# A one-hot comparison on VectorE: one instruction of two 16-bit tensors, or eight of a tensor and a per-partition scalar

## The chip, the cores and the metric

The kernel runs on one core of a Trainium2 chip (trn2). The metric is the device time of one launch in microseconds (us). Three runs of the kernel before took 4034.48, 4041.18 and 4054.85 us; their median, 4041.18 us, is the time before.

## The reference

Two graph layers over N = 6250 nodes of D = 128 features and E = 206250 directed edges, each residual and after a layer norm and a ReLU. The edges come sorted by their destination `dst`.

```
h = relu(layernorm(x))
y = segment_sum((h @ W_lin @ W_gcn)[src] * norm[:, None], dst) + b_gcn
x = x + relu(layernorm(y) * gamma + beta)             # layer 0
h = relu(layernorm(x))
q, k, v = h @ Wq, edge_attr @ Wk, edge_attr_2 @ Wv    # 4 heads
score = (q[node] * k).sum(head) * DH ** -0.5          # node = edge_index[0] = src
attn = softmax of score over the edges of one node
x = x + segment_sum(v * attn, node) @ Wo + bo         # layer 1 (biases left out here)
```

Layer 1 gathers each edge at its node `src`, but the edges are sorted by `dst`. So the kernel first has to give every edge a place in a table that is grouped by `src`, and to move the edge's row of `edge_attr` and `edge_attr_2` there. That is a counting sort, and the change lies in the part of it that ranks edges of the same group among one another.

## The kernel before, in words

**Groups and steps.** The nodes are cut into STILES = 196 sub-tiles of 32 nodes, and the group of an edge is its sub-tile, `src >> 5`. The 206250 edges lie on 128 partitions, 1612 columns in use. STREAMS = 8 columns, far apart from one another, make one step, so that there are STEPS = 202 steps of 1024 edges.

**The keys.** `front_block` (L516) comes first. On VectorE (DVE) it runs `source_counts` (L344), which shifts `src` right by 5, and copies the result, an f32 tensor `tiles`, into `keys_t`: step by step, eight streams a step, bf16, each key twice side by side (`w`, L360 to L362, four instructions), because `in_pairs` later reads a key in a pair of equal 16-bit values. Its last acts are the one-hot tensor of step 0 (`tile_hots`) and the first rows of every sub-tile in the table (`part_base`, L399).

**The ranking stage.** `scatter_stage` (L617) then runs 202 steps, written out by hand in one list for each engine; the instructions of an engine run in that order. For step i:

- DVE, `rank(i)` (L776): first `hot(i + 1)`, the one-hot tensor of the next step. It waits until the count of step i - 2 is done (`counted`), as there are AMONG = 3 buffers of it, and then `tile_hots` (L392) compares the eight keys of each partition with the ruler 0 to 195: a row of 8 x 196 = 1568 bf16 values of 0 and 1 in `among[(i + 1) % 3]`. Its end raises `hot_ready`.
- PE, `rank(i)` (L941): waits for `hot_ready` and makes four matmuls of 392 columns (L938) of that tensor with a triangular matrix, which add onto four PSUM banks, how many edges of the same sub-tile stand on lower partitions. Each half raises `ranked`.
- DVE again: waits for `ranked` and multiplies the banks with the one-hot tensor. L784 takes the first half in one instruction of 784; L788, L790 and L792 take the second; each half raises `selected`.
- ScalarE (ACT), `sums(i)`: adds up the products of each stream (L692, seven instructions), which gives the edge's place in the table; L695 turns the eight places into integers and raises `places_ready`.
- PE, `count(i)` (L953): after `selected`, four matmuls with the complementary matrix bring the banks to the counts after this step; the last raises `counted`.
- GpSimd (POOL), `scatter_rows` (L595): for each of the eight columns an indirect DMA (L613) that writes 128 rows from `ring` to their places in the table. In this stage POOL does so for steps 0 to 113, and between them gathers keys (L764), where it waits for PE's group sums. The other steps' rows are sent later, by the stages behind.
- SP loads the rows of the edges into `ring` (three buffers), as the scatters free them.

**What stands between.** The same lists carry layer 0's other work, at fixed steps: on DVE the second half's rows (after step 0, with a copy from one partition to a row), node keys (L796 and on), lists of groups (`group_lists`, L467, steps 6 to 9), the layer norm, degree one-hots (L847), a split into three bf16 parts, and from step 47 on `edge_hots` (L902, L905) and sums of PSUM banks (L911). ACT evacuates the group sums from PSUM (L731), PE makes those group sums (L1024) and the aggregation of layer 0 (L1043). Some 30 us after the last rank the stage ends, and the layers follow; they use neither `keys_t` nor `among`.

The order on PE, for step i, is written out as follows; what DVE's one-hot tensor of step i has to be ready for is the first line.

```
for i in range(STEPS):
    rank(i)
    for j in late(degree_batches, i): degrees(j)
    for j in late(hots, i): groups(j)
    group_sums(i)
    count(i)
    for j in early(degree_batches, i): degrees(j)
    for t in features_of(i): features(t)
    start_sums(i)
    for j in early(hots, i): groups(j)
```

Of the kernel before, what the change touches and what calls it, by code (L numbers as in the profile page):

```python
# [20 lines left out]
F32 = mybir.dt.float32  # L21
I32 = mybir.dt.int32
BF16 = mybir.dt.bfloat16
F16 = mybir.dt.float16
ALU = mybir.AluOpType
# [3 lines left out]
P = 128  # L29
# [12 lines left out]
STILES = -(-N // SN)  # L42
# [20 lines left out]
PAD_KEY = P * P - 1  # L63
# [12 lines left out]
STREAMS = 8  # L76
KRING = 3
STEPS = -(-USED // STREAMS)
# [3 lines left out]
LANES_BANK = LANES // RANK_BANKS  # L82
# [40 lines left out]
AMONG = 3  # L123
# [15 lines left out]
def stream(s):  # L139

    return s * (STEPS - 1) + max(s - SHORT, 0), STEPS - (s < SHORT)
# [73 lines left out]
def in_pairs(ap, n):  # L215

    return ap.rearrange("p c (a w) -> p c a w", a=1).to_broadcast([P, ap.shape[1], n // 2, 2])
# [126 lines left out]
def source_counts(nc, m, dve, c):  # L344


    whole, tiles = m["whole"], m["tiles"]
    c(dve.tensor_scalar(whole, m["raw"]["src"][:, :], SN_BITS + LO_BITS, None, ALU.arith_shift_right))
    for w in range(2):
        last = dve.tensor_copy(m["his"][:, :, w], whole)  # L350
# [4 lines left out]
    for w in range(2):  # L355
        last = dve.tensor_copy(m["los"][:, :, w], whole)
    c(last)
    c(dve.memset(m["keys_t"][:, STEPS - 1, :, :], float(PAD_KEY)))
    for first, end in ((0, SHORT), (SHORT, STREAMS)):
        at, n = stream(first)  # L360
        for w in range(2):
            dve.tensor_copy(m["keys_t"][:, 0:n, first:end, w], tiles[:, at:at + (end - first) * n].rearrange("p (s i) -> p i s", i=n))  # L362
        dve.tensor_copy(m["sources"][:, 0:n, first:end], m["raw"]["src"][:, at:at + (end - first) * n].rearrange("p (s i) -> p i s", i=n))

    for q in range(STREAMS):
        first, n = stream(q)
        k = q % 2
        need(dve, m["src_hot_read"], q - 1)
        for hot_n, key, wide in (("hot_hi", "his", HIS), ("hot_lo", "los", LOS)):
            last = dve.tensor_tensor(m[hot_n][k][:, 0:n, :].rearrange("p c (l w) -> p c l w", w=2),  # L370
                                     m["iota_l"][:, 0:wide].rearrange("p (a l w) -> p a l w", a=1, w=2).to_broadcast([P, n, wide // 2, 2]),
                                     in_pairs(m[key][:, first:first + n, :], wide), ALU.is_equal)
# [18 lines left out]

def tile_hots(m, dve, i):  # L392

    dve.tensor_tensor(m["among"][i % AMONG].rearrange("p (s t w) -> p s t w", s=STREAMS, w=2),
                      m["ruler"][:, :].rearrange("p (a t w) -> p a t w", a=1, w=2).to_broadcast([P, STREAMS, STILES // 2, 2]),
                      in_pairs(m["keys_t"][:, i, :, :], STILES), ALU.is_equal).then_inc(m["hot_ready"], 1)


def part_base(m, dve, c, part):  # L399
# [116 lines left out]
def front_block(nc, m):  # L516

    with nc.Block() as block:
# [8 lines left out]
        @block.vector  # L527
        def _(dve):
            c = Chain(dve, m["dve_chain"])
            dve.wait_ge(m["consts"], 1)  # L530
            dve.wait_ge(m["src_loaded"], 32)
            source_counts(nc, m, dve, c)
            m["chain_at"] = c.n
# [83 lines left out]
def scatter_stage(nc, m):  # L617
# [149 lines left out]
    def vector(dve):  # L767
# [4 lines left out]
        def hot(i):  # L772
            need(dve, m["counted"], i - (AMONG - 1))
            tile_hots(m, dve, i)
# [1304 lines left out]
def gnn_kernel(nc, x, src, dst, kv, W_lin, W_gcn, b_gcn, gamma, beta, Wq, bq, Wk, bk, Wv, bv, Wo, bo, out):  # L2079
    m = dict(x=x, kv=kv, out=out, keys={"dst": dst, "src": src})  # L2080
# [9 lines left out]
    with ExitStack() as whole:  # L2090
        def place(stack, name, shape, dt=F32):
            return stack.enter_context(nc.sbuf_tensor(name, shape, dt))
# [18 lines left out]
        with ExitStack() as front:  # L2111
# [5 lines left out]
            with ExitStack() as sorting:  # L2117
                for name, shape, dt in (
                        ("before", [P, P], F32), ("before_b", [P, P], BF16), ("not_before", [P, P], BF16), ("ident_b", [P, P], BF16), ("ident_h", [P, P], F16),
                        ("w12", [P, D], F32),  # L2120
                        ("same", [P, STREAMS // 2, HG], F32), ("delta", [HM, HIS], F32),
                        
                        ("row_base", [P, STREAMS, STILES], F32), ("keys_t", [P, STEPS, STREAMS, 2], BF16), ("place_f", [P, 2, STREAMS], F32), ("second_row", [P, LANES_BANK], F32), ("many_s", [P, 2], F32),
                        ("among_all", [P, AMONG, LANES], BF16), ("ruler", [P, STILES], BF16), ("ruler_w", [P, HC, GW], F16), ("pad_keys", [P, 2], F16),
                        ("cnt", [P, 64], F32), ("flag_in", [P, 3], F32), ("over", [1, 2], F32),
                        ("starts", [P, KEY_BATCHES], I32), ("key_rows", [P, KEY_RING, 2 * P], F16), ("edge_keys", [P, 2, 2 * P, 2], F16), ("iota_l", [P, P], F16),
                        ("of_tile", [P, 2], F32),
                        ("tab", [P, RING, GC, 2], I32), ("row_st", [P, 2, SC], I32), ("pair_st", [P, 2, SC, 2], I32),
                        ("parts", [P, NT, 3, D], BF16)):
                    m[name] = place(sorting, name, shape, dt)  # L2130
# [20 lines left out]
                at = 2 * STREAMS * HIS * LOS  # L2151
# [8 lines left out]
                at = 6 * STILES  # L2160
# [18 lines left out]
                at = 5 * COLS + max(PART_EXTRA)  # L2179
# [5 lines left out]
                at = 2 * COLS  # L2185
# [10 lines left out]
                at = 5 * NGD  # L2196
# [67 lines left out]
```

## Time and profile before

| | |
|---|---|
| time, median of three runs | 4041.18 us (4034.48 to 4054.85) |
| the profiled execution | 4047.66 us |
| its span, first to last instruction | 4045.7 us |
| instructions | 63593 |
| mean granted clock of TensorE | 0.828 of full speed |
| the chain that ended last, by engine | PE 50%, unnamed 20%, ACT 10%, DVE 10%, issue 8% |
| DMA | 751 MB, mean 186 GB/s |

The profile is that of one execution; its span is what the trace's times refer to, and the profiled execution's own time lies 2 us above it. Engines are PE (TensorE matmuls), PEld (TensorE weight loads, beside PE), DVE (VectorE), ACT (ScalarE), POOL (GpSimd) and SP (SyncE). A line such as L394 is that of the kernel. "a <- b" in a list of instructions is output and inputs by the program's names; in a list of waits it is who waited, and what came last before it went on. Some names are those of the first use of a memory that is shared: `bank` is any PSUM bank, `row_base` stands for the products of the selects and `work` for scratch. "remote" is a releaser that the profile does not name. The share of busy time is an average over all stages.

### The profile page before, as it was taken

The numbers are of one execution on the slowest core, as the hardware profiler recorded it, in microseconds if no ns is written. First come the engines' busy times: TensorE is split into PE (matmuls) and PEld (weight loads), VectorE is DVE, ScalarE is ACT, GpSimd is POOL, SyncE is SP. The second block draws the span as 40 slices with busy tenths as digits, with TensorE's granted clock in tenths as the row PEclk, the third lists the DMA queues.
The fourth block names the chain that finished last, engine by engine and source line by source line (L and its number), as shares of the span: only waits on it lengthen the run. The fifth ranks groups of instructions, "written<-read, shape, count | busy, mean of one in ns | idle before, by whom it ended". The sixth has DMA issues, their size and how long they took to land.

```text
span 4045.7 us, 63593 instructions
## 1 busy us (share of the span) xinstructions
PE 2778.1 (69%) x20446; PEld 1991.9 (49%) x20446; DVE 2396.5 (59%) x4644; ACT 1877.1 (46%) x6123; POOL 1931.1 (48%) x1876
## 2 busy tenths in 40 slices
PE   4343465364756656565608662999999999999998
PEld 2112342142433334333305341777777777788887
DVE  7574687364656546455518880455554555688886
ACT  0232346253645545455407451454554444566663
POOL 5785606535354354453570376566766676100000
PEclk8555666687888878787759775999999999999999
DMA  3655413434343343433460596999999999777771
GB/s 118 192 166 155 139 35 101 147 101 132 93 136 106 104 136 97 135 114 105 124 190 1 148 283 208 323 335 338 349 333 325 339 327 333 237 222 222 222 222 34
DMA packets 551790, 751.01 MB, mean 186 GB/s; under 512 B 192170, under 2 KB 427774, under 8 KB 551466
## 3 DMA queue, kind: packets, MB, share of 16 engines
q1 hardware_dynamic: 422426, 439.00, 36.8%
q0 software_dynamic: 96160, 291.60, 19.5%
q10 hardware_dynamic: 32880, 16.39, 1.4%
q8 instruction: 167, 2.74, 0.3%
q14 instruction: 157, 1.29, 0.1%
HBM read 500.16 MB, written 246.06 MB: 184 GB/s over the span
## 4 chain that ended last, share of the span: by engine, by line
PE 50%; another core or an unknown queue 20%; ACT 10%; DVE 10%; issue 8%; DMA 0%; DVEq 0%; ACTq 0%; SPq 0%
PE bank L1620 9%; PE bank L1647 8%; PE bank L1043 8%; PE bank L1629 5%; PE bank L1024 5%; PE bank L938 4%; PE bank L1638 4%; ACT row_base L692 3%; ACT work L731 3%; PE bank L1614 2%; DVE parts L847 2%; ACT kT L1675 1%; PE bank L985 1%; ACT ex L1691 1%
## 5 line engine op out<-in xcount | busy, mean ns | idle before, releaser
L613 POOL DMA_INDIRECT table_s<-ring,place x1612 | 1739.9, 1079 | 872.9 <-issue 447.0
L1024 PE MATMUL bank<-xres 128*128 128x98 bf16 x3136 | 264.1, 220 | 685.3 <-ACT work L731 450.6
L731 ACT CAST work<-bank 128x392 bf16<-128x392 f32 x784 | 360.0, 499 | 798.6 <-remote 564.5
L692 ACT ACTIVATE row_base<-row_base 128x196 f32<-128x196 f32 x1414 | 495.8, 355 | 195.7 <-DVE row_base L784 146.2
L784 DVE TENSOR_TENSOR row_base<-bank,among_all 128x784 f32<-128x784 f32 x202 | 196.5, 973 | 653.6 <-remote 365.5
L1024 PEld LDWEIGHTS bank<-xres 128*128 128x128 bf16 x3136 | 183.3, 103 | 778.2 <-ACT work L731 507.1
L1043 PE MATMUL bank<-parts,work 128*128 128x384 bf16 x2401 | 507.6, 371 | 0.0
L1682 ACT COPY exT<-bank 128x384 f32<-128x384 f32 x596 | 269.2, 483 | 464.6 <-PE bank L1638 205.5
L1620 PE MATMUL bank<-kT,G 128*128 128x512 f32 (+2 forms) x1192 | 477.5, 509 | 8.0 <-ACT kT L1675 7.3
L1647 PE MATMUL bank<-kv_rows,exT 128*128 128x129 f32 x3576 | 477.4, 280 | 1.7 <-ACT exT L1682 1.6
L1647 PEld LDWEIGHTS bank<-kv_rows,exT 128*128 128x128 f32 x3576 | 441.4, 196 | 3.4 <-ACT exT L1682 3.0
L1723 DVE TENSOR_REDUCE gmax<-bank 128x1 f32<-128x384 f32 (+1 forms) x400 | 301.4, 754 | 235.6 <-PE bank L1620 148.6
L1675 ACT COPY kT<-bank 128x384 f32<-128x384 f32 x596 | 275.4, 485 | 178.9 <-PE bank L1629 171.2
L1043 PEld LDWEIGHTS bank<-parts,work 128*128 128x128 bf16 x2401 | 255.9, 110 | 184.5 <-issue 81.1
L1629 PE MATMUL bank<-ident,kv_rows 128*128 128x128 f32 x1788 | 300.9, 281 | 60.5 <-ACT exT L1682 32.3
L764 POOL DMA_INDIRECT key_rows<-table_k,starts x25 | 27.7, 1108 | 631.6 <-PE bank L1024 523.8
L902 DVE TENSOR_TENSOR xres<-iota_l,edge_keys 128x2048 bf16<-128x2048 f16 x196 | 239.7, 1223 | 110.7 <-remote 61.7
L1100 DVE SCALAR_TENSOR_TENSOR place<-kv_rows,iota_h 128x768 bf16<-128x768 f32 (+1 forms) x392 | 296.1, 755 | 14.7 <-DMA kv_rows<-table_s 14.0
L1629 PEld LDWEIGHTS bank<-ident,kv_rows 128*128 128x128 f32 x1788 | 212.5, 142 | 166.1 <-issue 87.6
L1691 ACT ACTIVATE ex<-bank,shift 128x384 f32<-128x384 f32 (+1 forms) x400 | 293.0, 733 | 0.0
L938 PE MATMUL bank<-among_all,not_before 128*128 128x392 bf16 x808 | 202.4, 372 | 114.8 <-DVE row_base L784 65.8
L692 ACT ACTIVATION_READ_ACCUMULATOR row_base<-row_base 128x1 f32 x1414 | 268.2, 190 | 0.0
(299 smaller groups left out, 4090.4 us busy)
## 6 DMA issues: line engine op xcount, KB each, us to landing
kv_rows<-table_s SPq DMA_DIRECT2D x196, 816.0 KB
ring<-in_kv SPq DMA_DIRECT2D x278, 512.0 KB
kv_rows<-table_s SPq DMA_DIRECT2D x204, 408.0 KB, 4.0
ring<-in_kv POOLq DMA_DIRECT2D x124, 512.0 KB
table_s<-ring,place POOLq DMA_INDIRECT x1612
G<-G_dram SPq DMA_DIRECT2D x400, 64.0 KB
G_dram<-gst ACTq DMA_DIRECT2D x50, 256.0 KB
x_dram<-xres ACTq DMA_DIRECT2D x5, 640.0 KB
```

Source lines behind the costliest of these rows:

```text
L613: pool.indirect_dma_start(out=m["table_s"], out_offset=bass.IndirectOffsetOnAxis(ap=m["place"][0:n, i, k:k + 1], axis=0), in_=m["ring"][0: ...
L692: last = nc.scalar.activation(at, at, ACT.Identity, accum_out=m["place_f"][:, i % 2, h * STREAMS // 2 + k:h * STREAMS // 2 + k + 1])
L731: nc.scalar.copy(m["blocks"][:, t % 2, :, at:at + 4 * GN].rearrange("p h (g w) -> p g h w", w=GN), m["bank"][4 + e % 2][:, 0:4 * GW].rearr ...
L938: return pe.matmul(m["banks"][:, b, 0:LANES_BANK], weights[:, :], m["among"][i % AMONG][:, b * LANES_BANK:(b + 1) * LANES_BANK], start=Fal ...
L1024: last = pe.matmul(m["bank"][4 + e % 2][:, g * GW:(g + 1) * GW], m["hot_l"][:, k, x * 4 + g, :], m["hot_w"][:, k, x * 4 + g, :], start=(g ...
L1043: last = pe.matmul(out, m["blocks"][:, t % 2, h, :], m["parts"][:, h, :, :].rearrange("p k d -> p (k d)"), start=False, stop=(h == TILES - 1))
L1620: last = pe.matmul(out[:, first:end], m["G"][:, ring(n, GSLOTS), :], keys[:, first:end], start=False, stop=True, skip_group_check=True)
L1629: last = pe.transpose(turned[e % TURNS][:, j * P:(j + 1) * P], m["kv_rows"][:, slot(n) + h, j, 0:D], m["ident"][:, :])
L1647: last = pe.matmul(out, m["exT"][:, of, j * P:(j + 1) * P], m["kv_rows"][:, slot(n) + h, j, D:D + VW], start=(h == 0 and j == 0), stop=(h ...
L1675: nc.scalar.copy(m["kT"][:, of, :], turned[e % TURNS][:, 0:SGE]).then_inc(m["copied"], 1)
L1691: nc.scalar.activation(m["ex"][:, :, :].rearrange("p h e -> p (h e)")[:, of * SGE:(of + wide) * SGE], of_scores(n), ACT.Exp, bias=m["shift ...
L1723: dve.tensor_reduce(gmax, of_scores(n), AX_X, ALU.max).then_inc(m["reduced"], 1)
```

## The change

`keys_t` becomes an f32 tensor of [128, STEPS, 8], each key once, so that the two conversions for each of the two groups of streams (L362, four instructions) become one for each (two). `tile_hots` becomes eight instructions: for each stream k a `tensor_scalar` that compares the ruler, 128 x 196 bf16, with one f32 value per partition, the key `keys_t[:, i, k]`, and writes the 196 values of that stream. The output, its type and place stay as they were; the eighth instruction raises `hot_ready`. The pad keys of the last step are set in the new shape. Nothing else changes: no wait, no buffer count, no order.

```
--- before.py
+++ after.py
@@ -355,11 +355,10 @@
     for w in range(2):
         last = dve.tensor_copy(m["los"][:, :, w], whole)
     c(last)
-    c(dve.memset(m["keys_t"][:, STEPS - 1, :, :], float(PAD_KEY)))
+    c(dve.memset(m["keys_t"][:, STEPS - 1, :], float(PAD_KEY)))
     for first, end in ((0, SHORT), (SHORT, STREAMS)):
         at, n = stream(first)
-        for w in range(2):
-            dve.tensor_copy(m["keys_t"][:, 0:n, first:end, w], tiles[:, at:at + (end - first) * n].rearrange("p (s i) -> p i s", i=n))
+        dve.tensor_copy(m["keys_t"][:, 0:n, first:end], tiles[:, at:at + (end - first) * n].rearrange("p (s i) -> p i s", i=n))
         dve.tensor_copy(m["sources"][:, 0:n, first:end], m["raw"]["src"][:, at:at + (end - first) * n].rearrange("p (s i) -> p i s", i=n))
 
     for q in range(STREAMS):
@@ -391,9 +390,9 @@
 
 def tile_hots(m, dve, i):
 
-    dve.tensor_tensor(m["among"][i % AMONG].rearrange("p (s t w) -> p s t w", s=STREAMS, w=2),
-                      m["ruler"][:, :].rearrange("p (a t w) -> p a t w", a=1, w=2).to_broadcast([P, STREAMS, STILES // 2, 2]),
-                      in_pairs(m["keys_t"][:, i, :, :], STILES), ALU.is_equal).then_inc(m["hot_ready"], 1)
+    for k in range(STREAMS):
+        last = dve.tensor_scalar(m["among"][i % AMONG][:, k * STILES:(k + 1) * STILES], m["ruler"][:, :], m["keys_t"][:, i, k:k + 1], None, ALU.is_equal)
+    last.then_inc(m["hot_ready"], 1)
 
 
 def part_base(m, dve, c, part):
@@ -2120,7 +2119,7 @@
                         ("w12", [P, D], F32),
                         ("same", [P, STREAMS // 2, HG], F32), ("delta", [HM, HIS], F32),
                         
-                        ("row_base", [P, STREAMS, STILES], F32), ("keys_t", [P, STEPS, STREAMS, 2], BF16), ("place_f", [P, 2, STREAMS], F32), ("second_row", [P, LANES_BANK], F32), ("many_s", [P, 2], F32),
+                        ("row_base", [P, STREAMS, STILES], F32), ("keys_t", [P, STEPS, STREAMS], F32), ("place_f", [P, 2, STREAMS], F32), ("second_row", [P, LANES_BANK], F32), ("many_s", [P, 2], F32),
                         ("among_all", [P, AMONG, LANES], BF16), ("ruler", [P, STILES], BF16), ("ruler_w", [P, HC, GW], F16), ("pad_keys", [P, 2], F16),
                         ("cnt", [P, 64], F32), ("flag_in", [P, 3], F32), ("over", [1, 2], F32),
                         ("starts", [P, KEY_BATCHES], I32), ("key_rows", [P, KEY_RING, 2 * P], F16), ("edge_keys", [P, 2, 2 * P, 2], F16), ("iota_l", [P, P], F16),
```

## Rows read from the trace of the kernel before

**Rows 1.** The page, busy time of each engine, share of the span, instructions.
```profile
PE 2778.1 (69%) x20446; PEld 1991.9 (49%) x20446; DVE 2396.5 (59%) x4644; ACT 1877.1 (46%) x6123; POOL 1931.1 (48%) x1876
```

**Rows 2.** Instructions on the tile among_all: duration min/median/max in ns, first and last start.
```profile
L394 DVE TENSOR_TENSOR among_all<-ruler,keys_t x202: 955/970/978, 57.8 to 2242.8; 128x1568 bf16<-128x1568 bf16 x101
```

**Rows 3.** Windows of the ranking stage: us, busy of PE, PEld, DVE, ACT, POOL; PEclk, DMA.
```profile
57.00:270.00 213.00, 83.94 (x316) 36.55 (x317) 148.28 (x267) 52.80 (x278) 137.85 (x116) 0.53 0.54 159
...
270.00:620.00 350.00, 174.93 (x1870) 112.06 (x1866) 227.28 (x344) 110.81 (x531) 157.76 (x142) 0.63 0.37 114
...
620.00:680.00 60.00, 29.99 (x150) 12.88 (x149) 55.40 (x80) 46.21 (x139) 47.39 (x26) 0.62 0.29 89
...
680.00:2166.00 1486.00, 828.56 (x6031) 494.98 (x6029) 756.62 (x1198) 683.08 (x2748) 717.84 (x679) 0.78 0.39 120
...
2166.00:2260.00 94.00, 84.80 (x704) 53.19 (x705) 81.58 (x132) 76.75 (x310) 0.00 (x0) 1.00 0.00 1
```

**Rows 4.** Groups of DVE by form: count, busy us, mean ns, idle before.
```profile
L784 DVE TENSOR_TENSOR row_base<-bank,among_all 128x784 f32<-128x784 f32 x202 | 196.5, 973 | 653.6 <-remote 365.5 <-PE bank L938 138.2 <-ACT row_base L692 108.0
...
L788 DVE TENSOR_TENSOR row_base<-bank,among_all 128x392 f32<-128x392 f32 x202 | 112.6, 557 | 20.1 <-remote 18.9 <-issue 0.5 <-ACT row_base L692 0.4
...
L790 DVE TENSOR_TENSOR row_base<-bank,among_all 128x196 f32<-128x196 f32 x202 | 71.2, 353 | 0.0
...
L354 DVE TENSOR_SCALAR parts<-parts 128x1616 int32<-128x1616 int32 x1 | 1.0, 1002 | 0.0
...
L477 DVE TENSOR_SCALAR at_si<-work 128x196 int32<-128x196 f32 x2 | 0.7, 374 | 0.0
...
L331 DVE TENSOR_SCALAR work<-work 128x196 int32<-128x196 int32 x2 | 0.5, 262 | 0.1
...
L490 DVE TENSOR_SCALAR work<-parts,work,before 128x174 f32<-128x174 f32 x1 | 0.4, 372 | 1.1 <-DVE work L489 1.1
...
L489 DVE TENSOR_SCALAR work<-parts,work 128x174 f32<-128x174 f32 x1 | 0.3, 311 | 1.1 <-DVE work L488 1.1
...
L510 DVE TENSOR_SCALAR many_s<-work 128x1 f32<-128x1 f32 x2 | 0.3, 154 | 1.8 <-remote 1.8
```

**Rows 5.** Waits of the stage, 57 to 2260 us: total, times, longest.
```profile
ACT work L731 <- remote: 564.5, 93, 65.0
...
POOL key_rows L764 <- PE bank L1024: 523.8, 21, 31.6
...
PE bank L1024 <- ACT work L731: 450.6, 187, 69.5
```

**Rows 6.** Timeline of DVE: start, duration in us, instruction.
```profile
102.83 0.97 DVE L394 TENSOR_TENSOR among_all<-ruler,keys_t 128x1568 bf16<-128x1568 bf16 x1
...
103.72 0.97 DVE L784 TENSOR_TENSOR row_base<-bank,among_all 128x784 f32<-128x784 f32 x1
...
105.08 0.35 DVE L790 TENSOR_TENSOR row_base<-bank,among_all 128x196 f32<-128x196 f32 x1
...
105.35 0.35 DVE L792 SCALAR_TENSOR_TENSOR row_base<-bank,among_all 128x196 f32<-128x196 f32 x1
```

**Rows 7.** Timeline of DVE and POOL near 127 us.
```profile
127.12 0.97 POOL L613 DMA_INDIRECT table_s<-ring,place  x1 [0.30 <-issue]
...
127.21 0.26 DVE L331 TENSOR_SCALAR work<-work 128x196 int32<-128x196 int32 x1
...
127.80 0.35 DVE L333 TENSOR_SCALAR work<-work 128x196 f32<-128x196 f32 x1
```

**Rows 8.** Timeline of DVE and POOL near 1002 us.
```profile
1001.98 0.97 DVE L394 TENSOR_TENSOR among_all<-ruler,keys_t 128x1568 bf16<-128x1568 bf16 x1
...
1002.32 1.47 POOL L613 DMA_INDIRECT table_s<-ring,place  x1 [0.30 <-issue]
```

**Rows 9.** Group of POOL's scatters in the stage, 57 to 2260 us.
```profile
L613 POOL DMA_INDIRECT table_s<-ring,place x936 | 1032.7, 1103 | 352.2 <-issue 282.1 <-ACT place L695 69.5 <-DMA ring<-sources 0.3
```

**Rows 10.** Instructions of L362: duration min/median/max in ns.
```profile
L362 DVE CAST keys_t<-parts x4: 843/850/861, 15.6 to 18.6; 128x804 bf16<-128x804 f32 x2, 128x808 bf16<-128x808 f32 x2
```

More of the change, by code:

```diff
@@ L357, in source_counts @@
     c(last)
-    c(dve.memset(m["keys_t"][:, STEPS - 1, :, :], float(PAD_KEY)))
+    c(dve.memset(m["keys_t"][:, STEPS - 1, :], float(PAD_KEY)))
     for first, end in ((0, SHORT), (SHORT, STREAMS)):
         at, n = stream(first)
-        for w in range(2):
-            dve.tensor_copy(m["keys_t"][:, 0:n, first:end, w], tiles[:, at:at + (end - first) * n].rearrange("p (s i) -> p i s", i=n))
+        dve.tensor_copy(m["keys_t"][:, 0:n, first:end], tiles[:, at:at + (end - first) * n].rearrange("p (s i) -> p i s", i=n))
         dve.tensor_copy(m["sources"][:, 0:n, first:end], m["raw"]["src"][:, at:at + (end - first) * n].rearrange("p (s i) -> p i s", i=n))
@@ L392, in tile_hots @@
 def tile_hots(m, dve, i):
-    dve.tensor_tensor(m["among"][i % AMONG].rearrange("p (s t w) -> p s t w", s=STREAMS, w=2),
-                      m["ruler"][:, :].rearrange("p (a t w) -> p a t w", a=1, w=2).to_broadcast([P, STREAMS, STILES // 2, 2]),
-                      in_pairs(m["keys_t"][:, i, :, :], STILES), ALU.is_equal).then_inc(m["hot_ready"], 1)
+    for k in range(STREAMS):
+        last = dve.tensor_scalar(m["among"][i % AMONG][:, k * STILES:(k + 1) * STILES], m["ruler"][:, :], m["keys_t"][:, i, k:k + 1], None, ALU.is_equal)
+    last.then_inc(m["hot_ready"], 1)
 def part_base(m, dve, c, part):
@@ L2121, in gnn_kernel @@
                         ("same", [P, STREAMS // 2, HG], F32), ("delta", [HM, HIS], F32),
-                        ("row_base", [P, STREAMS, STILES], F32), ("keys_t", [P, STEPS, STREAMS, 2], BF16), ("place_f", [P, 2, STREAMS], F32), ("second_row", [P, LANES_BANK], F32), ("many_s", [P, 2], F32),
+                        ("row_base", [P, STREAMS, STILES], F32), ("keys_t", [P, STEPS, STREAMS], F32), ("place_f", [P, 2, STREAMS], F32), ("second_row", [P, LANES_BANK], F32), ("many_s", [P, 2], F32),
                         ("among_all", [P, AMONG, LANES], BF16), ("ruler", [P, STILES], BF16), ("ruler_w", [P, HC, GW], F16), ("pad_keys", [P, 2], F16),
```

## The prediction

> **What bounds the kernel now.** I read the page's busy times first [rows 1]: no engine is above 69% of the span of 4045.7 us, so none bounds all of it, and the price of a VectorE (DVE) edit depends on where it stands. The edited line, L394, runs 202 times, from 57.8 to 2242.8 us [rows 2], so I cut that stage into five stretches [rows 3]. DVE is busy 148 of 213 us at first, 227 of 350 in the second, 55 of 60 in the third, only 757 of 1486 in the long fourth, 82 of 94 in the last. What it waits for I read from the groups of DVE instructions: the select at L784, which follows the comparison on DVE, stands idle 654 us before it, 366 for something the profile cannot name ("remote"), 138 for PE, 108 for ACT [rows 4]. In the table of waits of the stage, ACT's evacuation L731 waits 564 us and PE's L1024 waits 451 us for L731 [rows 5]. PE and ACT carry most of the stage, and DVE carries the stretches in which it hardly stands still.
>
> **What the change costs on DVE.** Now one instruction of 1568 elements takes 970 ns [rows 2]. In the timeline the next one begins 0.89 us after it (102.83 to 103.72) though its record lasts 0.97 [rows 6]: 0.08 us overlap, so it costs 0.89 us. After the change there are eight of 196 elements, and only the eighth raises the semaphore for which PE waits: 1414 more DVE instructions in all, no DMA and nothing on the queues of SP and POOL.
>
> No row has such an instruction, so I build it from TENSOR_SCALAR rows [rows 4]. L354 (1616 elements of 32 bits) takes 1002 ns and L331 (196) 262: 740 ns for 1420 elements, 0.52 ns each, and 160 ns fixed. A scalar read from a column adds 61 ns: L490 (174 elements, two columns) 372 against L489 (174, one column) 311; and 311 is 160 + 91 + 60. For the element time there are two ends.
> - Slow end: 0.52 ns as in L331. 262 + 61 - 80 overlap = 243 ns, eight make 1.94 us, **+1.05 us** a step.
> - Fast end: none. L510, one element, takes 154; 154 + 61 - 80 = 135, eight make 1.08, **+0.19 us**. If the column's 61 ns were hidden as well, eight of 74 ns make 0.59, a gain of 0.30; no row excludes it outright.
>
> Between them I take 51 ns of elements, an estimate: L394 shows that 16-bit operands halve the time per element (970 less 160 over 1568 is 0.52 with two tensors read, where L788 less L790, f32, is 204 over 196, 1.04), L331 shows that an instruction with one tensor halves it at 32 bits too, and this instruction would have both. 160 + 51 + 61 - 80 = 192, eight make 1.53 us, **+0.64 us** a step. The Trainium skill, "VectorE: DVE Perf Modes", section on the perf-mode tier table, lists four elements a cycle for tensor_scalar on 16-bit data in SBUF and two for tensor_tensor; by its clock of 0.96 GHz the 196 elements are an estimated 51 ns too, and the sum the same. No row of this trace shows four.
>
> **The neighbour POOL.** While POOL issues its scatters, small one-tensor instructions are sometimes held up: L333, 196 elements, takes 0.35 us beside an L613 where L331 took 0.26 [rows 7], and of the two L477, 196 elements too, with a mean of 374, the other took 0.49 if one took 0.26 [rows 4]. L394 is not held (955 to 978 ns, [rows 2]); it is POOL that pays, an L613 of 1.47 us in place of 0.97 beside it [rows 8]. The eight last 1.5 us, a little over one L613 and its pause (0.97 + 0.30, [rows 7]); at 0.09 to 0.23 us a hit I add **0.2 us** in the 101 of 202 steps that have an L613 within them, counted in the timeline of all 936 of the stage [rows 9]. POOL's own delay I cost at nothing: it stands idle in this stage waiting for PE at L764, 524 us [rows 5]. If that cover went, scatters would come late, and the loads of the next rows with them.
>
> **What of it reaches the end.** I took the waits of the stage from the code and the times from the trace, let every instruction start when the last of what it waits for ends, kept the lag it shows today behind that, and lengthened L394 by 0.64 (0.84 beside POOL). The end of the stage moves by 27.2 us: 13.7 by 267 us, 3.1 more by 615, 4.5 more by 688, 1.6 more by 2005, 4.3 to the end. By hand: up to 270 us, L784 follows L394 without idle time in 15 of 19 steps (one of them, at 103.72, in [rows 6]), and 15 x 0.84 is 12.6. In the fourth stretch it does so in 43 of 135 steps, but in runs of one to four, and the next wait for PE or ACT (mean 365.5 / 31, 12 us, for the largest kind) swallows them. If each step paid, it would be 202 x 0.64 + 101 x 0.2 = 149 us.
>
> Before the stage the change drops two of the four conversions at L362 [rows 10]: 850 ns less some 0.1 overlap, in a stretch where DVE goes without a pause: -1.5 us. The sum is +25.7. The profiled execution lasts 4047.7 us with what lies around its span, so 4073.4 there; the median of the runs shown, 4041.2, is 6.5 below it, so **4067 us** (+0.64%).
>
> **Rivals.**
> 1. *Not slower: the small instructions cost little beyond their elements.* Place: the start of each of the eight. If the fixed part is hidden but for 66 ns and the column is free, eight make 8 x (51 + 66) = 0.94 us, +0.05 a step: 1.9 us on the path in proportion to the 18.1 below, less 1.5: 4042. It decides up to +0.48 a step, 0.17 us for each of the eight: there the path grows by 18.1 less 1.5, still within 0.5%. For it: 196 elements at 1.04 ns are 204, and L790 and the instruction after it start 0.27 apart (105.08 to 105.35), 66 ns beyond the elements [rows 6]. Against it: the 61 ns of a column were paid in full in L490. The Trainium skill, "VectorE: DVE Perf Modes", section on the TRN2 errata, gives 58 cycles plus the elements over the mode's factor: by that estimate 8 x (58 + 49) = 856 cycles against 58 + 784 = 842 today, a wash, and 4040 us (the front's 1.5 less). The formula gives L331 58 + 98 cycles, 163 ns, where the trace has 262; the row decides.
> 2. *Two elements a cycle only*, so that the change does not do what its form suggests: +1.05 (+0.2) a step, 62.7 on the path, less 1.5: 4102. For it: no row has DVE faster than 0.52 ns an element.
> 3. *Every step pays*: 149 - 1.5, 4189. Against it: 757 of 1486 us busy in the fourth stretch.
> 4. *Each small instruction waits for a whole L613.* It would get two of the eight into each 0.30 us pause: four periods of 1.27, some +4.2 us in 101 steps, 197 on the path: 4237. Against it: L331 ran its plain 0.26 us inside an L613 [rows 7]. The Trainium skill, "SBUF — State Buffer", section on who interferes with whom, states such a lock between GpSimd and two-port DVE instructions for the whole of an instruction; in this trace the longest hold-up of a 196-element one is 0.23 us.
>
> **Chances.** Forecast with +0.5 to +0.9 us a step and most absorbed: 0.55 (4058 to 4086; about three quarters of it above the bound). Rival 1: 0.20. Rival 2: 0.13. Rival 3: 0.05. Rival 4: 0.03. Faster by any way, as with the hidden column (-0.30 a step moves the end by 6.3 us, 4033 with the front) or POOL freed from L394's hold: 0.04. A measurement of this kernel can tell some 0.5%, 20 us, from no change. Slower by more: 0.42 + 0.13 + 0.05 + 0.03 = 0.63; within: 0.13 of the forecast + 0.19 of rival 1 = 0.32; faster by more: 0.05. The range leaves out rivals 3 and 4, the faster cases and the upper half of rival 2: 4037 to 4103. The forecast alone spans 4058 to 4086.
>
> **What would show it.** The new line's group: 1616 instructions with a mean near 270 ns (rival 2: 320; rival 1: under 200), starts near 0.19 us apart, some of 0.35 to 0.5 only while POOL works. L784's idle time, 654 us today, near 530. The last of the comparison near 2269 instead of 2242.8 us; the time from there to the end unchanged. L613 beside the eight shorter than 1.47. Wrong I would be if L784's idle time stayed and the stage still grew by 100 us, or if PE's unnamed waits moved by more than DVE's.

## The result, and the profile after

The kernel after takes 4098.18 us (median of ten runs, 4083.97 to 4114.61), the kernel before in the same set of runs 4044.53 (ten runs, 4015.39 to 4064.99). The ratio is 1.0144, 95% interval 1.0112 to 1.0177: slower by 1.4%, where 0.64% was forecast. Two further sets of runs, each on one chip, gave 1.0307 and 1.0278 for the same pair (below). Runs of one kernel on one chip can fall into two groups a few per cent apart, so a ratio with an interval compares the faster ones of both kernels; where all runs but one are in the slower group, as in the first run of experiment 1 and with the dummies behind of experiment 6, the medians of all runs stand without an interval, and the traces of these two and of the second run of experiment 1 are of slower ones.

The page, busy time of each engine, against [rows 1], and one of its two queues of instruction loads (8 KB each, 157 in before):

```profile
PE 2786.5 (68%) x20446; PEld 1990.1 (49%) x20446; DVE 2506.1 (61%) x6056; ACT 1878.1 (46%) x6123; POOL 1914.1 (47%) x1876
...
q14 instruction: 168, 1.38, 0.1%
```

1412 more records on DVE and 110 us more busy time; PE, ACT and POOL do what they did. The new line by its tile, and the conversions left at L361, against [rows 2, 10]:

```profile
L394 DVE TENSOR_SCALAR among_all<-ruler,keys_t x1616: 251/267/459, 56.2 to 2291.3; 128x196 bf16<-128x196 bf16 x180
...
L361 DVE COPY keys_t<-parts x2: 839/841/843, 15.6 to 17.1; 128x804 f32<-128x804 f32 x1, 128x808 f32<-128x808 f32 x1
```

The first one-hot starts at 56.2 us instead of 57.8: the front gave its 1.6 us. The last step's comparison starts 47.2 us later (its first instruction at 2290.0, its eighth at 2291.3, where the one started at 2242.8), and the span grew by 45.8 (4045.7 to 4091.5). So all of the loss lies in the ranking stage, none behind it.

Timeline of DVE (start, duration): a step without a POOL scatter beside it, one beside scatters near 102 us, and one near 1001 us with POOL shown, against [rows 6, 8]:

```profile
2199.63 1.52 DVE L394 TENSOR_SCALAR among_all<-ruler,keys_t 128x196 bf16<-128x196 bf16 x8
2201.07 0.97 DVE L783 TENSOR_TENSOR row_base<-bank,among_all 128x784 f32<-128x784 f32 x1
...
101.71 1.55 DVE L394 TENSOR_SCALAR among_all<-ruler,keys_t 128x196 bf16<-128x196 bf16 x8
103.19 0.96 DVE L783 TENSOR_TENSOR row_base<-bank,among_all 128x784 f32<-128x784 f32 x1
...
1001.00 1.58 DVE L394 TENSOR_SCALAR among_all<-ruler,keys_t 128x196 bf16<-128x196 bf16 x8
1001.36 0.98 POOL L612 DMA_INDIRECT table_s<-ring,place  x1 [0.30 <-issue]
1002.50 0.96 DVE L783 TENSOR_TENSOR row_base<-bank,among_all 128x784 f32<-128x784 f32 x1
```

From the first of the eight to the select is 1.44 us alone and 1.48 and 1.50 beside scatters, where the one instruction took 0.89. Over the steps in which the select follows without idle time it is 1.44 us in 75 without a scatter beside the eight and 1.48 in 33 with one (up to 1.67): +0.56 and +0.60 us a step. That is less than the +0.64 and +0.84 of the forecast. The scatter beside the eight keeps its 0.98 us; beside L394 of before it took 1.47. Of the scatters that had no other two-tensor work in SBUF beside them, 51 of 85 took over 1.15 us beside the one comparison of before, and 4 of 115 beside the eight.

So the price on DVE was no larger than forecast, and yet the stage grew by nearly twice as much. The groups of the select and of POOL, idle time before them, against [rows 4, 5, 9]:

```profile
L783 DVE TENSOR_TENSOR row_base<-bank,among_all 128x784 f32<-128x784 f32 x202 | 196.4, 972 | 609.4 <-remote 489.1 <-PE bank L937 59.9 <-ACT row_base L691 57.1
...
L612 POOL DMA_INDIRECT table_s<-ring,place x936 | 1009.1, 1078 | 361.4 <-issue 281.0 <-ACT place L694 80.0 <-DMA ring<-sources 0.3
L763 POOL DMA_INDIRECT key_rows<-table_k,starts x25 | 27.1, 1086 | 681.1 <-PE bank L1023 476.9 <-DVE starts L869 108.4 <-PE bank L1014 94.6
```

DVE's select waits 44 us less in all, but for what the profile cannot name it waits 124 us more (489.1 against 365.5). And POOL waits for PE before its key gathers 476.9 + 94.6 = 571.5 us, where it was 523.8 [rows 5]: 47.7 more, about what the stage grew. POOL's scatters themselves are as many and hardly shorter. Windows of the stage, against [rows 3]:

```profile
56.00:270.00 214.00, 75.12 (x228) 31.22 (x228) 145.30 (x375) 48.50 (x257) 136.91 (x120) 0.52 0.56 165
270.00:620.00 350.00, 180.35 (x1930) 115.59 (x1931) 250.47 (x532) 110.41 (x525) 155.22 (x138) 0.63 0.36 110
620.00:680.00 60.00, 30.46 (x139) 11.95 (x136) 56.09 (x138) 44.27 (x154) 42.14 (x25) 0.59 0.28 87
680.00:2200.00 1520.00, 825.31 (x5986) 489.70 (x5986) 827.43 (x2132) 681.17 (x2716) 702.42 (x681) 0.77 0.38 118
2200.00:2300.00 100.00, 88.80 (x741) 54.50 (x740) 99.89 (x259) 82.10 (x330) 0.00 (x0) 1.00 0.01 1
```

Step by step, the start of the comparison lies behind that of before by -1.6 us at step 1, 5.7 at step 45 (about 620 us), 4.7 at step 55, 20.9 at step 102, 47.6 at step 144 and 47.2 at the last step. The stretch up to 620 us, where DVE hardly stands still, cost 7 us; the long fourth one, where it is half idle, cost 42.

**What the fourth stretch is made of.** It alternates. POOL scatters 24 or 32 times in a row (104 times in its last run), then waits about 25 us for PE before the next key gather. Two neighbouring windows of after, the first with POOL scattering, the second with POOL waiting (busy time of PE, PEld, DVE, ACT, POOL), and the select that ends the first:

```profile
942.30:969.00 26.70, 0.00 (x0) 0.00 (x0) 0.00 (x0) 2.16 (x13) 16.70 (x18) 0.52 0.64 194
969.00:999.00 30.00, 27.00 (x205) 16.31 (x205) 27.99 (x71) 24.01 (x99) 0.00 (x0) 0.92 0.07 17
...
969.11 0.97 DVE L783 TENSOR_TENSOR row_base<-bank,among_all 128x784 f32<-128x784 f32 x1 [33.49 <-remote]
```

For 26.7 us PE and DVE start nothing at all; the mean granted clock is 0.52, close to the lower level of 1.2 GHz; POOL scatters 18 times. Then, with POOL at rest, PE, DVE and ACT are 80 to 93% busy, at a mean granted clock of 0.92. The select waits for ranks whose matmuls the profile records 29 us earlier: in these stretches PE's semaphores rise long after the recorded end of the matmul (here 28 to 29 us after; in the trace of before, at 1238 us, 8 to 17; in POOL's waiting stretches 0.01). PE is held, and with it all. Cut at POOL's pauses of over 3 us, the trace of before has 100 steps from 757 to 2280 us in stretches with POOL at rest (681 us), and 47 in those with POOL at work (842 us).

### The profile page after: what moved, and what is told of

It reads as the page before. It is cut to its first block, busy times and chain, and to the rows that moved or that the text cites. A ratio compares the mean times of both kernels' runs of the same rounds, so it can differ in the third digit from the quotient of the medians.

```text
span 4091.5 us, 65005 instructions
## 1 busy us (share of the span) xinstructions
PE 2786.5 (68%) x20446; PEld 1990.1 (49%) x20446; DVE 2506.1 (61%) x6056; ACT 1878.1 (46%) x6123; POOL 1914.1 (47%) x1876
## 4 chain that ended last, share of the span: by engine, by line
PE 51%; another core or an unknown queue 17%; DVE 12%; issue 9%; ACT 8%; DMA 0%; DVEq 0%; SPq 0%; ACTq 0%
PE bank L1619 9%; PE bank L1042 9%; PE bank L1646 9%; PE bank L1628 5%; PE bank L1023 5%; PE bank L1637 4%; PE bank L937 4%; ACT work L730 3%; ACT row_base L691 3%; DVE parts L846 2%; PE bank L1613 2%; DVE among_all L394 1%; DVE row_base L783 1%; ACT kT L1674 1%
## 5 line engine op out<-in xcount | busy, mean ns | idle before, releaser
L612 POOL DMA_INDIRECT table_s<-ring,place x1612 | 1717.6, 1065 | 888.3 <-issue 444.1
L783 DVE TENSOR_TENSOR row_base<-bank,among_all 128x784 f32<-128x784 f32 x202 | 196.4, 972 | 609.4 <-remote 489.1
L763 POOL DMA_INDIRECT key_rows<-table_k,starts x25 | 27.1, 1086 | 681.1 <-PE bank L1023 476.9
L394 DVE TENSOR_SCALAR among_all<-ruler,keys_t 128x196 bf16<-128x196 bf16 x1616 | 312.9, 278 | 2.1 <-issue 1.1
L937 PE MATMUL bank<-among_all,not_before 128*128 128x392 bf16 x808 | 206.7, 379 | 126.5 <-DVE row_base L783 79.4
```

The source lines that it names most:

```text
L394: last = dve.tensor_scalar(m["among"][i % AMONG][:, k * STILES:(k + 1) * STILES], m["ruler"][:, :], m["keys_t"][:, i, k:k + 1], None, ALU. ...
L612: pool.indirect_dma_start(out=m["table_s"], out_offset=bass.IndirectOffsetOnAxis(ap=m["place"][0:n, i, k:k + 1], axis=0), in_=m["ring"][0: ...
L937: return pe.matmul(m["banks"][:, b, 0:LANES_BANK], weights[:, :], m["among"][i % AMONG][:, b * LANES_BANK:(b + 1) * LANES_BANK], start=Fal ...
```

## The experiments

Theory A: the stage alternates, and in the stretches in which POOL waits every step pays DVE's extra time in full. Theory B: 1414 more instructions have to be loaded; what costs is their count. Theory C: the prediction's, waits swallow most. Theory D came after the first four runs: only time that is not two-tensor work costs. There were three sets of runs (second to fourth, the first being that of the result), each on one chip: experiments 1 (first run), 2, 3 and the first of 4 in the second set, 1 (second run), 8, the dummies behind and a run of after in the fourth, the others in the third. Each kernel was timed in five rounds against the kernel before on its chip, but for the last.

**1. DVE's time alone, twice.** The comparison of five streams is made once more, into scratch.

```diff
 def tile_hots(m, dve, i):
+    dve.tensor_tensor(m["dump"][:, i % 2, :]..., m["ruler"]..., in_pairs(m["keys_t"][:, i, 0:5, :], STILES), ALU.is_equal)
     dve.tensor_tensor(m["among"][i % AMONG]...
```

> The kernel before, with a sixth-tenths-of-a-microsecond piece of work ahead of each comparison: the comparison of the first five streams (980 elements) once more, into a scratch tile. By the rows of before it costs 160 + 510 - 80 = 0.59 us of VectorE a step, about what the eight small instructions cost more than the one (0.55 to 0.61 us in the trace of after), with 202 instructions more instead of 1414. Theory A (the ranking stage alternates between stretches in which POOL scatters and stretches in which POOL waits at its key gather for PE; in the second kind every step pays VectorE's extra time in full): 35 to 65 us over before, and POOL's idle time before the gather up by about 45 us. Theory B (what costs is not time but 1414 more instructions, which need 11 more loads of 8 KB of code): under 10 us. Theory C (the prediction's: waits swallow most of it): about 22 us.

> The kernel before with 0.59 us more of two-tensor work ahead of each comparison, the same kernel as e1_dve_time, now beside the kernel after on one chip. Theory A (VectorE's time ahead of the select is what costs, whatever the kind): like the kernel after on this chip, ratio over 1.008. Theory D (two-tensor work of this length costs nothing): again 0.985 to 1.002 while after stands over 1.01. If after too lies near 1.00 on this chip, the first result was the chip's.

Measured: 3954.12 against 3983.38 us (medians of 12 and 23 runs, no interval), 0.7% less; and in the fourth set 1.0007 (0.9958 to 1.0056), where the kernel after stood at 1.0278. DVE is 111 us busier by the page of the second run (2507.5 against 2396.5), as much as in after, and in sum it costs nothing. Theory A's forecast of the time, 35 to 65 us over before, falls; its price for a step while POOL waits does not, as the split by POOL's stretches shows (after experiment 8).

**2. The count of instructions alone.** Seven waits on a satisfied semaphore.

```diff
 def tile_hots(m, dve, i):
+    for _ in range(7):
+        dve.wait_ge(m["consts"], 1)
     dve.tensor_tensor(m["among"][i % AMONG]...
```

> The kernel before, with seven waits on a semaphore that is long satisfied ahead of each comparison: 1414 more instructions on VectorE's queue, as in after, with hardly any work. A wait takes some 0.02 us in the trace of before, so seven take 0.14 us a step if they are not hidden. Theory A: 0 to 15 us over before. Theory B (code loading): 40 us or more, with some 11 more instruction transfers in the table of DMA queues. Theory C: 0 to 5 us.

Measured: 0.9997 (0.9963 to 1.0031). The program kept 795 of them as instructions of their own, which is 6 more loads of 8 KB (queue q14, from 157; after has 168). At theory B's price, 54 us for 11 loads, they would have cost 29 us; the interval ends at 12. B falls, as far as half of the instructions can tell.

**3. Three more of the eight.**

```diff
+    for k in range(3):
+        dve.tensor_scalar(m["dump"][:, i % 2, k * STILES:(k + 1) * STILES], m["ruler"][:, :], m["keys_t"][:, i, k:k + 1], None, ALU.is_equal)
     for k in range(STREAMS):
         last = dve.tensor_scalar(m["among"][i % AMONG]...
```

> The kernel after, with the comparison of three of the eight streams made twice (the second time into a scratch tile): 3 x 0.18 = 0.54 us of VectorE a step more, 606 instructions. Theory A: another 35 to 65 us, 90 to 120 over before, and it falls again into POOL's idle time before the key gather. Theory B: 606 of 1414 instructions, 20 to 25 us more than after. Theory C: some 20 us more than after.

Measured: 1.0173 (1.0131 to 1.0216), 69 us over before and not the 90 to 120 of theory A. After itself was not run in this set, and its cost differs from set to set, so between B and C this run doesn't choose. The sum that theory A gave is not reached; what a step at rest costs in it comes below.

**4. The place in the queue.** In the kernel after, and then in the kernel before, the next step's comparison moves behind this step's selects.

```diff
         def rank(i):
-            if i < STEPS - 1:
-                hot(i + 1)
             for h in range(2):
                 ...
+            if i < STEPS - 1:
+                hot(i + 1)
```

> The kernel after, with the eight instructions for the next step moved behind the selects of this step instead of ahead of them. Theory A, in its first form (in POOL's waiting stretches the loop runs PE, select, PE, and the comparison stands in it because it is queued ahead of the select): the eight go beside PE's count and group sums, and the time falls to that of before or below, 4000 to 4050 us. Theory A, in its second form (in these stretches VectorE itself is full, so that its order does not matter): 4080 to 4110 us as in after. Theory C says nothing of it beyond a fall of at most 25 us.

> The kernel before (one instruction of two tensors), with the comparison for the next step moved behind the selects of this step, as the run of after with its eight moved was 5.2% faster than before. If the place in the queue is all, this one is as fast or faster by what the eight cost, 3750 to 3820 us on a chip where before takes 3983 (ratio 0.94 to 0.96). If the gain needs the short instructions (a two-tensor instruction holds a scatter of POOL up from 0.97 to 1.47 us, the short ones do not), it gains much less: ratio 0.97 to 1.00.

Measured: after, moved: 0.9485 (0.9424 to 0.9546; the median of all six runs is 3814.65 us), far below the 4000 to 4050 us of theory A's first form. Before, moved: 3676.41 us, 0.9394 (0.9359 to 0.9429). The gain exceeds all that the comparison takes of DVE: 202 steps of 0.89 us are 180 us, and the moved kernel of before gained 237 (3913.39 less 3676.41). It doesn't need the short instructions; with them it is 0.9 points smaller, though in another set. The page of the moved kernel of before, the steps 55 to 144 in its window, and POOL's wait for PE:

```profile
PE 2751.8 (76%) x20446; PEld 1974.4 (54%) x20446; DVE 2391.5 (66%) x4644; ACT 1879.8 (52%) x6123; POOL 2043.4 (56%) x1876
...
704.00:1455.00 751.00, 522.46 (x3989) 314.34 (x3990) 497.38 (x791) 451.59 (x1805) 503.15 (x426) 0.88 0.49 151
...
POOL key_rows L764 <- PE bank L1024: 163.7, 12, 30.0
```

The same steps in before and in after:

```profile
768.00:1660.00 892.00, 545.30 (x3997) 326.81 (x3997) 498.55 (x790) 450.31 (x1805) 409.32 (x382) 0.81 0.37 114
```

```profile
775.00:1690.00 915.00, 546.22 (x3993) 324.75 (x3990) 545.76 (x1412) 450.41 (x1803) 396.12 (x382) 0.79 0.36 111
```

The work is the same, 498 us of DVE and 450 of ACT; 141 us of standing still are gone, and POOL waits 164 us instead of 524. After has 47 us more DVE work than before in these steps, and 23 us more time.

**5. The form.** The kernel before with its comparison cut into eight two-tensor instructions.

```diff
-    dve.tensor_tensor(m["among"][i % AMONG]..., in_pairs(m["keys_t"][:, i, :, :], STILES), ALU.is_equal).then_inc(m["hot_ready"], 1)
+    for k in range(STREAMS):
+        last = dve.tensor_tensor(m["among"][i % AMONG][:, k * STILES:(k + 1) * STILES]..., in_pairs(m["keys_t"][:, i, k:k + 1, :], STILES), ALU.is_equal)
+    last.then_inc(m["hot_ready"], 1)
```

> The kernel before, with its comparison cut into eight instructions of two 16-bit tensors, 196 elements each. Counted from the rows of before, each costs 160 + 102 - 80 = 182 ns, so VectorE has the same extra time as in after (+0.57 us a step) and the same number of instructions; only the kind of instruction differs. Theory A (VectorE's time a step is what costs): as after, ratio 1.010 to 1.018. Theory D (the extra time costs only as far as it does not come with two-tensor work beside POOL's scatters; the run with 0.59 us more of two-tensor work was 0.7% faster than before): ratio 0.985 to 1.003.

Measured: 1.0223 (1.0165 to 1.0280). Theory D falls: two-tensor work costs as well, once it comes in eight pieces. After itself stood at 1.0307 in this set, so by these ratios most of its cost comes without the 32-bit scalar.

```profile
L395 DVE TENSOR_TENSOR among_all<-ruler,keys_t x1616: 241/251/310, 57.8 to 2222.2; 128x196 bf16<-128x196 bf16 x180
```

**6. Three short dummies, ahead and behind.** On the kernel before, three scalar comparisons into scratch: first ahead of the comparison, then behind the selects.

```diff
 def tile_hots(m, dve, i):
+    for k in range(3):
+        dve.tensor_scalar(m["dump"][:, i % 2, k * STILES:(k + 1) * STILES], m["ruler"][:, :], m["ones"][:, k:k + 1], None, ALU.is_equal)
     dve.tensor_tensor(m["among"][i % AMONG]...
```

> The kernel before, with three of the short instructions of after (196 16-bit values and a 32-bit scalar per partition, into a scratch tile) ahead of each comparison: 3 x 0.18 = 0.54 us of VectorE a step more, in the kind that after uses; the comparison itself stays. Theory A: ratio 1.009 to 1.016. Theory D: the same, 1.005 to 1.016, against 0.993 for the same time in a two-tensor instruction. If neither time nor kind counts beside the way in which the steps fall against POOL's scatters: within 0.99 to 1.00 as with the two-tensor one.

> The kernel before, with three short scalar comparisons into a scratch tile, 0.54 us a step, behind the selects instead of ahead of the comparison (there they cost 1.7%). If the loop from PE's ranks over the select to PE's count is what a step's time consists of, work behind the select stands beside PE's work: ratio 0.995 to 1.008. If VectorE's time counts wherever it stands: 1.010 to 1.020.

Measured: ahead 1.0174 (1.0121 to 1.0228); behind 3874.04 against 3918.38 us (medians of 12 and 23 runs, no interval), 1.1% less than before. The same 0.54 us a step costs 1.7% in one place and gains in another, below the band that either theory gave. DVE's total alone does not set the stage.

**7. The kernel after again.**

> The kernel after, unchanged, so that it stands beside the others on one chip. All theories: ratio 1.010 to 1.018 as first measured. If it lies near 1.00 here, the cost depends on the chip and not on the kernel alone.

> The kernel after, unchanged, as the yardstick on this chip: 1.014 on one chip so far, 1.031 on another. Both theories: 1.010 to 1.035.

Measured: 1.0307 (1.0268 to 1.0346) and 1.0278 (1.0222 to 1.0333), about twice the 1.4% of the first set. The median of before in the four sets was 4044.53, 3983.38, 3913.39 and 3918.38 us; after took 4098.18, 4034.86 and 4018.78 in the first, third and fourth. Part of that may be one stall. Steps 45 to 55 in the windows of before (first set), of after (first and fourth set), of the kernel with seven waits, which is as fast as before, and of the second run of experiment 1:

```profile
626.00:768.00 142.00, 49.22 (x273) 24.32 (x271) 69.86 (x90) 59.30 (x190) 105.93 (x84) 0.62 0.51 155
```

```profile
632.00:775.00 143.00, 48.57 (x269) 23.98 (x270) 75.69 (x162) 59.23 (x190) 104.34 (x84) 0.58 0.50 154
```

```profile
627.00:763.00 136.00, 47.04 (x270) 23.29 (x270) 74.80 (x159) 59.01 (x190) 104.33 (x84) 0.60 0.52 162
```

```profile
621.00:696.00 75.00, 44.73 (x281) 23.26 (x281) 69.44 (x90) 60.19 (x193) 63.66 (x38) 0.70 0.37 116
```

```profile
607.00:693.00 86.00, 47.22 (x270) 23.39 (x270) 74.63 (x98) 59.11 (x190) 71.98 (x47) 0.64 0.40 124
```

The same ten steps with the same work take 75 to 86 us or 136 to 143: in the second kind one hold of PE of 37 to 53 us stands in them, while POOL scatters 84 times instead of 38 to 47. All four traces of after (with experiment 8) have it, at 135 to 143 us, and so have the eight two-tensor instructions and the three more of the eight, at 142: every kernel whose whole comparison comes in eight pieces ahead of the select. All other variants lack it, at 75 to 91 us. Before had it in the first set; in the others no trace of it was taken. If it lacks it there, that is 60 of the 100 to 120 us; this is argued, not shown.

**8. The prices.** Series of instructions ahead of the first one-hot tensor.

```diff
+    for n, count in ((98, 6), (196, 6), (392, 6), (784, 4), (1568, 2)):
+        for k in range(count):
+            last = dve.tensor_scalar(flat[:, k * n:(k + 1) * n], wide[:, 0:n], key[:, k:k + 1], None, ALU.is_equal)
+        c(last)
...
     tile_hots(m, dve, 0)
```

> The kernel after, with series of instructions ahead of its first one-hot tensor, into buffers not yet in use, to read their prices: a 16-bit tensor and a 32-bit scalar per partition at 98, 196, 392, 784 and 1568 elements; the scalar as a constant; the same with 32-bit tensors; two 16-bit tensors. The prediction's terms: 0.26 ns an element (four a cycle) and 141 ns beside it, so starts 192 ns apart at 196 elements, 243 at 392, 345 at 784. Its slow end: 0.52 ns an element, 243 ns apart at 196 elements, 345 at 392. With a constant scalar 61 ns less.

Groups of DVE by form (L390: 16-bit tensor and scalar column; L393: constant scalar; L397: 32-bit; L401: two tensors); mean ns of one after the busy us:

```profile
L401 DVE TENSOR_TENSOR among_all<-parts 128x784 bf16<-128x784 f16 x4 | 2.0, 561 | 0.0
L390 DVE TENSOR_SCALAR among_all<-parts,keys_t 128x392 bf16<-128x392 f16 x6 | 1.5, 316 | 0.0
L397 DVE TENSOR_SCALAR row_base<-parts,keys_t 128x196 f32<-128x196 f32 x6 | 1.5, 314 | 0.0
L390 DVE TENSOR_SCALAR among_all<-parts,keys_t 128x784 bf16<-128x784 f16 x4 | 1.4, 420 | 0.0
L390 DVE TENSOR_SCALAR among_all<-parts,keys_t 128x196 bf16<-128x196 f16 x6 | 1.2, 266 | 0.0
L401 DVE TENSOR_TENSOR among_all<-parts 128x196 bf16<-128x196 f16 x6 | 1.1, 254 | 0.0
L390 DVE TENSOR_SCALAR among_all<-parts,keys_t 128x98 bf16<-128x98 f16 x6 | 1.0, 242 | 0.0
L393 DVE TENSOR_SCALAR among_all<-parts 128x196 bf16<-128x196 f16 x6 | 0.8, 205 | 0.0
```

Twice the elements add 24, 50 and 104 ns: 0.26 ns an element. By the starts in the trace they follow one another at 154, 180, 231 and 334 ns, the constant scalar at 120, two tensors at 171 for 196 and 479 for 784. So 180 is 69 fixed + 60 for the column + 51 of elements.

**The sum over all traces.** For each trace: the time from the select of step 45 to that of the last step; of it, the gaps of PE of over 4 us between one recorded matmul and the next, summed from the trace; and what is left.

| kernel | steps 45 to 201, us | PE's gaps over 4 us | rest |
|---|---|---|---|
| before (first set) | 1624 | 504 | 1120 |
| after (first, third, fourth set) | 1666, 1622, 1625 | 543, 518, 522 | 1123, 1104, 1104 |
| seven waits | 1564 | 431 | 1133 |
| long dummy ahead, two sets | 1551, 1575 | 416, 449 | 1135, 1126 |
| three short dummies ahead | 1580 | 450 | 1130 |
| eight two-tensor | 1617 | 483 | 1133 |
| three more of the eight | 1609 | 466 | 1142 |
| three short dummies behind | 1365 | 348 | 1017 |
| after, moved | 1331 | 182 | 1149 |
| before, moved | 1232 | 128 | 1104 |

But for the dummies behind the selects, the rest lies between 1104 and 1149 us whatever DVE has to do; what differs is how long PE stands still. In the first set the change added 42 us to these steps, 39 of them in PE's gaps.

That the rest stays level is a balance, though, and no sign that DVE's time is free. The same steps, split by what POOL does (at rest are its pauses of over 3 us; a step belongs where its select starts; one execution each):

| kernel | DVE ahead of the select, us a step over before | POOL at work: us, steps | POOL at rest: us, steps | us a step at rest |
|---|---|---|---|---|
| before (first set) | 0 | 972, 57 | 652, 99 | 6.6 |
| seven waits | 0 | 984, 67 | 579, 89 | 6.5 |
| eight two-tensor | 0.48 | 963, 64 | 654, 92 | 7.1 |
| three short dummies ahead | 0.54 | 968, 73 | 612, 83 | 7.4 |
| after, first set | 0.56 | 951, 54 | 714, 102 | 7.0 |
| after, third set | 0.56 | 959, 64 | 663, 92 | 7.2 |
| after, fourth set | 0.56 | 955, 64 | 670, 92 | 7.3 |
| long dummy ahead, second set | 0.58 | 976, 73 | 575, 83 | 6.9 |
| long dummy ahead, fourth set | 0.58 | 974, 71 | 601, 85 | 7.1 |
| three more of the eight | 1.10 | 963, 74 | 646, 82 | 7.9 |
| after, moved | | 1100, 124 | 231, 32 | 7.2 |
| before, moved | | 1071, 132 | 162, 24 | 6.7 |

While POOL is at rest, a step does pay DVE's extra time: 6.5 to 6.6 us without it, 6.9 to 7.4 with 0.48 to 0.58 us more ahead of the select, 7.9 with 1.10 more, and the long instruction pays like the short ones. (Without PE's gaps over 4 us in them the same steps take 5.9 to 6.0, 6.2 to 6.7 and 7.2.) While POOL works, with the comparison ahead of the select, the time is nearly fixed (951 to 984 us) and the number of steps that get done is not: 54 to 74 of the 156. Those that are left over follow at rest, at about 7 us each. In the first set the 99 steps at rest became 0.42 us dearer (42 us) and three more were left for it (21 us), against 21 us less with POOL at work: the 42 in all. The long dummy pays at rest as well, but 71 to 73 of its steps get done beside the scatters, where seven waits had 67 and after 54 to 64. The moved kernels gain by this number, 124 and 132; a step of theirs at rest is no cheaper.

## Why the prediction held and where it failed

- *The price on DVE* held: 1.44 us a step against 1.53 forecast without POOL, 1.48 against 1.73 beside it. The element time that no row of before showed, four a cycle, is what the Trainium skill, "VectorE: DVE Perf Modes", section on the perf-mode tier table, lists, and experiment 8 agrees (0.26 ns). The column's 61 ns was measured as 60; the fixed part less overlap as 69, not 80. Rival 2 needed two elements a cycle: refuted, and that its 4102 us lies near the result is chance. Rival 1 put the starts 117 ns apart and held up to 171; they are 180. The Trainium skill's formula, "VectorE: DVE Perf Modes", section on the TRN2 errata, makes 107 cycles of it, an estimated 111 ns at that page's 0.96 GHz; a constant scalar takes 120, the column of this kernel 180, and the measurement decides.
- *POOL beside it* was over-priced: +0.04 us a step, not +0.2. Single records of up to 0.46 us are there, but the instruction behind starts hardly later. Rival 4, waiting for whole scatters, is refuted (it needed some 4.2 us more a step). Of the lock between GpSimd and two-port DVE instructions that the Trainium skill, "SBUF — State Buffer", states in its section on who interferes with whom, the trace shows little here: a scatter of 0.98 us beside the eight.
- *The front*: -1.6 us for -1.5. *The time behind the stage*: 1800 us from the last comparison to the end, against 1803; unchanged, as forecast.
- *What of it reaches the end* failed. The step said that the stage ends 27.2 us later: 16.8 by 615 us, 4.5 by 688 and 5.9 behind that, as "the next wait for PE or ACT ... swallows them". It was 48.8, the front's 1.6 not counted: 7 by 620 us, none more by step 55, then 42 behind it. Two things in the step were wrong. No wait swallows the extra time while POOL is at rest: by the table above, about 0.4 us a step is paid there in 99 steps. And the replay kept every unnamed lag at the length that it had before, where the select's unnamed waits grew by 124 us, more than DVE's busy time (110), and PE's own, at L937, from nothing to 41. That unnamed waits could move so is what the prediction named as a way to be wrong, though it looked for it on PE alone. With the measured +0.56 and +0.60 us a step, the replay would have given less still, and been further off.
- *Each step pays* (rival 3, 4189) isn't what happened in sum either, but it comes close for the steps with POOL at rest. Beside the scatters, whose time hardly changes, DVE's extra time doesn't show.
- The sign held, and the range held the time, on the strength of a price that was right and a transfer to the end that was wrong by a factor of 1.8; that the range held it is partly luck, as in two other sets the ratio (1.0307, 1.0278) is beyond the range's end (4103 of 4041, 1.015).

**What stays open.** Why PE is held while POOL scatters, and why the order and the cutting of DVE's work decide how many steps get done beside the scatters: one long instruction ahead of the comparison costs nothing in sum, several short ones cost 1.4 to 3.1%, the same work behind the selects gains. Loads of instruction code are an obvious suspect, and the traces speak against them: of PE's gaps over 4 us, 41 of 50 in before and 34 of 42 in after pass without the landing of a load on either of the two queues of instruction loads. No experiment here separates what is left by a mechanism. Spreading POOL's scatters evenly over the steps, so that they never come thirty in a row, would test it; that wasn't tried.

## What to carry to other kernels

A stage's mean busy share hides an alternation: cut the windows at the points where another engine (here POOL at its gather) starts and stops waiting, and ask in which kind of stretch the time goes, how many steps get done in each and what one costs there. A wait that the profile cannot name is not a constant; a forecast that carries it over unchanged needs a wide range on that account, on top of that for the instruction's price. Before making an instruction cheaper, try its place in the queue: the comparison behind the selects gained 6.1% with no other edit, and it is the fastest version here.

## What the runs showed of the hardware

- While POOL issued indirect DMAs in a row, PE could stand still for 26.7 us (after, 942 to 969 us), and its semaphores rose 8 to 17 us behind the recorded matmuls in before and up to 29 in after; with POOL at rest they rose 0.01 us behind.
- A 16-bit tensor with a 32-bit scalar column runs at 0.26 ns an element, and the column costs 60 ns for each instruction: at 196 elements more than the 51 ns of the elements themselves. Two 16-bit tensors of 196 elements start closer together (171 ns) than tensor and column (180).
- A scatter beside a two-tensor comparison of 1568 elements took 1.47 us, beside the eight short ones 0.98 (medians of those with no other two-tensor work in SBUF beside them: 1.45 and 0.97).
- The kernel before took 3913 to 4045 us in four sets of runs, a difference of 3.3%, more than the change made in any of them.
